# The second layer's inverse deviations computed on GpSimd

## The chip, the cores and the metric

The kernel runs on one core of one Trainium2 chip. The metric is the device time of one execution in microseconds (us). TensorE (PE) multiplies matrices, VectorE (DVE) and ScalarE (ACT) work elementwise, GpSimd (POOL) does elementwise work and issues the indirect DMAs, and SyncE (SP) issues the plain DMAs. Each engine runs its own instructions in order and waits for the others by semaphores.

## The reference, cut to what matters

```python
def _layernorm(x, axis=-1, eps=1e-05):
    m = jnp.mean(x, axis=axis, keepdims=True)
    v = jnp.var(x, axis=axis, keepdims=True)
    return (x - m) / jnp.sqrt(v + eps)

x = L0_attn_x                          # 16 x 256 x 128
xn = _layernorm(x)
s = _L0_attn_ref(xn, ...)              # softmax attention with a distance bias
g = _silu(_L0_ffn_ref(xn, ...))        # shared expert + 8 routed experts, top 2
x = x + s * g
xn = _layernorm(x)                     # the one whose deviations are concerned here
s = _L1_attn_ref(xn, ...)
g = _silu(_L1_ffn_ref(xn, ...))        # one chosen expert per batch row
x = x + s * g
```

Everything is float32.

## The kernel before

The 4096 rows of 128 values lie as 32 tiles of 128 rows; four tiles make a chunk, so there are 8 chunks c. The first layer's routed experts work on 71 units u of 128 rows, gathered from a scratch table in DRAM. Per unit, TensorE runs gate_up(u) (line 474) and down_e(u) (line 486), ScalarE the Silu gate(u) (line 1602) and the weighted output down_e(u) into YS (line 1609), VectorE picks the expert's weights in choose_w(u) (line 1126) and multiplies in hidden(u) (line 1117), and GpSimd scatters the unit's result from YS to the table yc_scratch (line 2010), one indirect DMA a unit, waiting for `s_ys`. gate_up(u) waits for hidden(u - 2), since the two score buffers in PSUM alternate from unit 36 on, and then loads a register with the expert's address. From unit 36 on the down_e matmuls of the next unit wait for ScalarE's copy of the unit before.

The order on each engine is written out by hand, as a list of calls. The second layer begins inside the expert phase for the chunks whose results are complete. For chunk c the steps are: gated(c) on ScalarE (Silu of the summed FFN, line 1712), gate_s(c) on VectorE (lines 1255 and 1257, the new x), stats1(c) (mean and variance into MV, lines 913 and 916, `s_mv1`), root1(c) on ScalarE, norm1(c) on VectorE, turn1(c) on TensorE (transpose, line 634), turn1(c) on ScalarE (line 1721), then the projection proj(c) and the rest of the layer.

root1(c) is a Sqrt over MV with eps as bias, 128x4 values into RS (line 1534), and signals `s_sd1`. norm1(c) waits for it, takes the reciprocal of RS (line 921), and scales the four tiles with it (line 924), signalling `s_xn`. ScalarE's activation functions live in table sets; a change of set shows in the trace as an ACT_TABLE_LOAD with the line of the activation behind it. Sqrt, Silu, Exp and Gelu cause such loads here.

ScalarE's order has root1(0) and root1(1) behind gate(55), root1(2) and root1(3) around down_e(68) near the end of the expert phase, root1(4) to root1(6) behind ff_down(3) of the second layer's FFN and root1(7) behind ff_down(4).

VectorE's order around chunk 0 and 1 is hidden(55), choose_w(60), norm1(0), choose_w(61), hidden(56), norm1(1), hidden(57), choose_w(62), hidden(58). TensorE's is down_e(53), turn_x(15), gate_up(57), down_e(54), turn1(0), gate_up(58), down_e(55), proj(0), down_e(56), gate_up(59), turn1(1). ScalarE's is down_e(52), gated(3), down_e(53), gate(56), turn_x(15), down_e(54), gate(57), turn1(0), gate(58), down_e(55). norm1(2) and norm1(3) follow hidden(70).

Of the kernel before, what the change touches and what calls it, by code (L numbers as in the profile page):

```python
# [11 lines left out]
ALU = mybir.AluOpType  # L12
# [5 lines left out]
NC = 8  # L18
NE = 8
NU = 71  # L20
# [3 lines left out]
EPS = 1e-5  # L24
# [50 lines left out]
def program(nc, D, out):  # L75
    with ExitStack() as ctx:
        def sb(name, shape, dt=F32):
            return ctx.enter_context(nc.sbuf_tensor(name, shape, dt))

        def sem(name):  # L80
            return ctx.enter_context(nc.semaphore(name))

        X = sb("X", [128, NT, 128])
        XA = sb("XA", [128, NT, ROW])
# [14 lines left out]
        MV = sb("MV", [128, NT, 2])  # L99
        RS = sb("RS", [128, NT])  # L100
        NM = sb("NM", [128, NT])
        SU = sb("SU", [128, NT])
        EPSB = sb("EPSB", [128, 1])
        BFC = sb("BFC", [128, 3, 256], BF16)
        RW = sb("RW", [128, 8, 32])
        RB = sb("RB", [128, 23, 8])
# [69 lines left out]
        s_hh, s_wc, s_hhe, s_hm, s_mv1, s_xn, s_attn = (sem(n) for n in (  # L176
            "h_shared", "w_chosen", "h_expert", "head_mask", "moments1", "xn", "attention"))
        s_hb, s_ctr, s_pi, s_ot, s_lt, s_neg, s_chosen = (sem(n) for n in (
            "head_weights", "centered", "pi", "attn_out", "sel_logits", "sel_negmax", "chosen"))
        s_t, s_br, s_end = sem("ffn_out"), sem("bias_rows"), sem("end")  # L180

        s_sd, s_xt, s_ft, s_f, s_prob, s_ex, s_s, s_sg, s_sh = (sem(n) for n in (
            "deviation", "xt", "ft", "f", "prob", "exp_scores", "s0", "silu_gate", "shared_out"))
        s_xg, s_sge, s_ys, s_gated, s_sd1, s_xt1, s_n2, s_w, s_a1 = (sem(n) for n in (
            "xg", "silu_expert", "ys", "gated", "deviation1", "xt1", "norm2", "w_kept", "a1"))
        s_selx, s_soft, s_px, s_wob, s_h1, s_rt, s_g1 = (sem(n) for n in (
            "sel_exp", "soft", "pi_spread", "wout_weighted", "h1", "reasoned", "end_silu"))

# [6 lines left out]
        def c_(n):  # L195
            return C[:, CW[n][0]:CW[n][1]]
# [129 lines left out]
        def _(e):  # L326
            def warm(n):

                for _ in range(n):
                    e.matmul(PS[6][:, 0:256], BFC[:, 1, 0:128], BFC[:, 1, :], start=True, stop=True)  # L330

# [20 lines left out]
            def ranks(g):  # L352
# [5 lines left out]
                else:  # L358
                    e.wait_ge(s_pos, 1)
                e.matmul(PS[2][:, 0:n], BFC[:, 0, 0:128], BFC[:, 2, 0:n], start=True, stop=True)  # L360
                e.matmul(PS[2][:, 256:256 + n], BFC[:, 1, 0:128], BFC[:, 2, 0:n], start=True, stop=True).then_inc(p_rt, 1)

# [544 lines left out]
        def _(e):  # L907
# [11 lines left out]
            def normalize(c, done):  # L919
                r = slice(4 * c, 4 * c + 4)  # L920
                e.reciprocal(RS[:, r], RS[:, r]).then_inc(s_vec, v.up())
                e.wait_ge(s_vec, v.n)
                for t in range(4 * c, 4 * c + 4):
                    m = e.tensor_scalar(XA[:, t, 0:128], X[:, t, :], MV[:, t, 0:1], RS[:, t:t + 1], ALU.subtract, ALU.mult)  # L924
                m.then_inc(done, 1)
# [13 lines left out]
            def up(j):  # L939
                e.wait_ge(p_u, j + 1)  # L940
                e.wait_ge(s_sg, j + 1)
                if j >= 3:
                    e.wait_ge(p_dn, (j - 3) // 2 + 1)
                e.tensor_tensor(HHS[:, j % 3, :], SGS[:, j % 3, :], PS[4 + 2 * (j % 2)][:, :], ALU.mult).then_inc(s_hh, 1)  # L944
# [24 lines left out]
            def top(g, p, m, i, oh):  # L969

                n, ts, r8 = routing(g)
                e8 = c_("e8").rearrange("p (e t) -> p e t", e=NE)[:, :, 0:n]

                def over_e(ap):
                    return ap[:, ts].unsqueeze(1).broadcast_to([128, NE, n])

                e.tensor_reduce(m[:, ts], te(r8[p]), AX, ALU.max).then_inc(s_vec, v.up())
                e.wait_ge(s_vec, v.n)
                e.tensor_tensor(r8[2], r8[p], over_e(m), ALU.is_equal).then_inc(s_vec, v.up())
                e.wait_ge(s_vec, v.n)  # L980
                e.tensor_tensor(r8[3], r8[2], e8, ALU.mult).then_inc(s_vec, v.up())
                e.wait_ge(s_vec, v.n)
                e.tensor_reduce(i[:, ts], te(r8[3]), AX, ALU.min).then_inc(s_vec, v.up())
                e.wait_ge(s_vec, v.n)
                e.tensor_tensor(r8[oh], e8, over_e(i), ALU.is_equal).then_inc(s_vec, v.up())
                e.wait_ge(s_vec, v.n)
# [5 lines left out]
            def second(g):  # L992
# [4 lines left out]
                top(g, 0, m2, i2, 5)  # L997
                e.tensor_tensor(BFC[:, 2, 0:8 * n].rearrange("p (e t) -> p e t", e=NE), r8[4], r8[5],
                                ALU.add).then_inc(s_mask, 1)
# [140 lines left out]
            e.wait_ge(d_c, 16)  # L1140
            e.tensor_copy(BFC[:, 0, 0:128], c_("upper")).then_inc(s_upper, 1)
            up(0)
# [93 lines left out]
            for lo in (64, 96):  # L1236
# [3 lines left out]
                m = e.tensor_copy(br[lo:128, :], both[lo:128, :])  # L1240
# [21 lines left out]
                moments(4 * c, 4, s_mv1)  # L1262

            def norm1(c):
                e.wait_ge(s_sd1, c + 1)
                normalize(c, s_xn)

            def weigh(c):
                bb = slice(2 * c, 2 * c + 2)
# [261 lines left out]
        def _(e):  # L1531
            def deviation(c, done):
                t = slice(4 * c, 4 * c + 4)
                e.activation(RS[:, t], MV[:, t, 1], ACT.Sqrt, bias=EPSB[:, :], scale=1.0).then_inc(done, 1)

# [62 lines left out]
            def gate(u):  # L1598
                e.wait_ge(p_ge, u + 1)
                if u >= 3:  # L1600
                    e.wait_ge(s_hhe, u - 2)
                e.activation(SGE[:, u % 3, :], PS[u % 3 if u < BESIDE else u % 2][:, 0:256], ACT.Silu, bias=0.0, scale=1.0).then_inc(s_sge, 1)  # L1602
# [109 lines left out]
                e.activation(four(F, c), PS[k][:, :].rearrange("p (t d) -> p t d", d=128), ACT.Silu, bias=0.0,  # L1712
                             scale=1.0).then_inc(s_gated, 1)

            def root1(c):
                e.wait_ge(s_mv1, c + 1)
                deviation(c, s_sd1)

            def turn1(c, k):
                e.wait_ge(p_x1, c + 1)  # L1720
                e.activation(tile(XT, 4 * c, 4), PS[k][:, :], ACT.Copy, bias=0.0, scale=1.0).then_inc(s_xt1, 1)
# [106 lines left out]
            gated(2, 4)  # L1828
            down_e(51)
            gate(55)  # L1830
            root1(0)
            root1(1)
            down_e(52)
            gated(3, 7)
            down_e(53)
# [35 lines left out]
            down_e(66)  # L1871
            gate(70)
            down_e(67)
            root1(2)
            down_e(68)
            root1(3)
            down_e(69)
            soft(0)
            down_e(70)
# [27 lines left out]
            ff_down(2, 0)  # L1907
            ff_up(4, 6)
            ff_down(3, 4)
            root1(4)  # L1910
            root1(5)
            root1(6)
            ff_down(4, 3)
            root1(7)
            ff_up(5, 0)
            turn1(4, 3)
            ff_up(6, 6)
# [56 lines left out]
        @block.gpsimd  # L1974
        def _(e):
            e.memset(ZB[:, :], 0.0).then_inc(s_zero, 1)
            e.wait_ge(s_zero, 1)
            e.memset(ZB[:, 128:129].bitcast(I32), NOWHERE).then_inc(s_zero, 1)
            e.memset(EPSB[:, :], EPS).then_inc(s_const, 1)
            e.memset(ONE[:, :], 1.0).then_inc(s_const, 1)  # L1980
            e.memset(BFC[:, 1, :], 1.0).then_inc(s_const, 1)
            e.memset(ROWS3[:, :], 0.0).then_inc(s_rows3, 1)
            e.wait_ge(s_rows3, 1)
            for r in (0, 64, 96):
                e.memset(ROWS3[r:r + 1, :], 1.0).then_inc(s_rows3, 1)
            e.wait_ge(s_rows3, 4)

            for c in range(CA):
                e.wait_ge(s_xa, c + 1)
                e.tensor_copy(four(XB, c), four(XA, c)).then_inc(s_xb, 1)  # L1990

            def dispatch(g):
                e.wait_ge(s_cols, g + 1)
                e.wait_ge(s_places, g + 1)
                if g == 0:
                    e.wait_ge(s_xb, CA)
                else:
                    e.wait_ge(s_xba, NC - CA)
                for t in range(4 * CA * g, 4 * CA * g + NTS[g]):
                    for s, T in ((0, XA), (1, XB)):  # L2000
                        e.indirect_dma_start(out=xs, out_offset=bass.IndirectOffsetOnAxis(ap=POS[:, s, t:t + 1], axis=0),  # L2001
                                             in_=T[:, t, :], in_offset=None, bounds_check=NE * STRIDE - 1,
                                             oob_is_err=False).then_inc(d_disp[g], 16)

            dispatch(0)
            dispatch(1)
            for u in range(NU):
                g, j = divmod(u, 4)
                e.wait_ge(s_ys, u + 1)
                e.indirect_dma_start(out=yc,  # L2010
                                     out_offset=bass.IndirectOffsetOnAxis(ap=XS[:, g % 4, j, 128:129].bitcast(U32), axis=0),
                                     in_=YS[:, u % 8, :], in_offset=None, bounds_check=NB * 128 * 4 - 1,
                                     oob_is_err=False).then_inc(d_y[u % 8], 16)


def constants():
# [56 lines left out]
```

## Time and profile before

| | us |
|---|---|
| median of 3 runs | 339.13 |
| lowest and highest run | 338.89, 342.37 |
| span of the profiled execution | 338.1 |

The profiled execution is one run of the program; its span goes from the first to the last instruction. Busy shares are averages over the whole span. In a timeline every row gives the start, the duration, the engine and line, the operation with what it writes and reads, and in brackets the idle time of the engine before it and what ended it.

### The profile page before, as it was taken

To read this page: it belongs to the slowest core of one execution; us is meant where nothing else is said; L and a number is where in the kernel's file an instruction comes from. 1 tells how busy PE (TensorE), PEld (TensorE's weight loads), DVE (VectorE), ACT (ScalarE), POOL (GpSimd) and SP (SyncE) were. 2 spreads that over 40 slices of the span, in tenths; PEclk is the share of its full clock that TensorE was granted. 3 is DMA by queue.
4 is the path that set the end of the run, shared out by engine and by line. 5 is a ranking of instruction groups with operands and counts; after the bars stand their busy time and mean duration, and the time that the engine had idled before them with its cause. 6 is when DMAs were issued, how large, how long until landed. Compare 5 with 4: busy or idle time off the path is not lost.

```text
span 338.1 us, 7770 instructions
## 1 busy us (share of the span) xinstructions
PE 312.5 (92%) x2077; PEld 259.6 (77%) x2077; DVE 208.9 (62%) x779; ACT 206.7 (61%) x504; POOL 138.5 (41%) x152
## 2 busy tenths in 40 slices
PE   7879999999999799999998899898879999989994
PEld 6657555669999799999988767688854588768793
DVE  4999792225776765556544457665365848578465
ACT  2296754348776666565654435674586768897772
POOL 2200577777777746666664434454540000000000
PEclk9999999999999999999999999999997999999999
DMA  6980023113431113333333721111006532017403
GB/s 187 294 367 4 32 66 104 56 49 87 105 95 57 48 33 89 94 92 87 103 94 108 261 65 35 55 33 33 31 7 244 120 77 57 3 32 211 133 17 109
DMA packets 29321, 31.91 MB, mean 94 GB/s; under 512 B 7120, under 2 KB 22610, under 8 KB 29152
## 3 DMA queue, kind: packets, MB, share of 16 engines
q1 hardware_dynamic: 24960, 22.97, 24.1%
q0 software_dynamic: 4320, 8.47, 7.5%
q8 instruction: 18, 0.29, 0.4%
q14 instruction: 23, 0.19, 0.2%
HBM read 19.86 MB, written 12.01 MB: 94 GB/s over the span
## 4 chain that ended last, share of the span: by engine, by line
PE 72%; DVE 11%; ACT 5%; issue 5%; SPq 2%; DMA 2%; DVEq 1%; ACTq 0%
PE PS L474 19%; PE PS L486 9%; PE PS L414 4%; PE PS L690 3%; PE PS L401 3%; PE PS L440 3%; PE PS L698 3%; PE PS L626 2%; PE PS L390 2%; PE PS L392 2%; PE PS L627 2%; PE PS L642 2%; PE PS L628 2%; DVE XA L924 2%; PE PS L454 2%
## 5 line engine op out<-in xcount | busy, mean ns | idle before, releaser
L2010 POOL DMA_INDIRECT yc_scratch<-YS,XS x71 | 71.6, 1009 | 61.1 <-ACT YS L1609 44.6
L474 PE MATMUL PS<-XG,XT 128*128 128x128 f32 x568 | 76.7, 278 | 6.9 <-issue 3.0
L474 PEld LDWEIGHTS PS<-XG,XT 128*128 128x128 f32 x568 | 69.0, 192 | 10.1 <-issue 6.3
L1126 DVE COPY XT<-WE 128x512 f32 x71 | 30.9, 435 | 38.5 <-issue 21.3
L1602 ACT ACTIVATE EP<-PS 128x256 f32<-128x256 f32 x71 | 27.0, 383 | 43.3 <-PE PS L474 42.3
L486 PE MATMUL PS<-WE,EP 128*128 x284 | 43.9, 278 | 1.9 <-ACT YS L1609 1.8
L2001 POOL DMA_INDIRECT xs_scratch<-XA,POS x32 | 31.4, 981 | 29.9 <-DVE POS L1035 20.5
L486 PEld LDWEIGHTS PS<-WE,EP 128*128 128x128 f32 x284 | 37.6, 191 | 5.9 <-issue 5.9
L1117 DVE TENSOR_TENSOR EP<-EP,PS 128x256 f32<-128x256 f32 x71 | 29.6, 417 | 18.4 <-PE PS L486 15.9
L2001 POOL DMA_INDIRECT xs_scratch<-XB,POS x32 | 31.2, 976 | 9.8 <-issue 9.8
L1609 ACT ACTIVATE YS<-PS,XS 128x128 f32<-128x128 f32 x71 | 26.0, 366 | 5.2 <-PE PS L486 2.0
L944 DVE TENSOR_TENSOR EP<-EP,PS 128x512 f32<-128x512 f32 x16 | 10.8, 684 | 17.4 <-PE PS L392 17.4
L924 DVE TENSOR_SCALAR XA<-X,MV,RS 128x128 f32<-128x128 f32 x64 | 18.8, 362 | 0.6
L1578 ACT ACTIVATE EP<-EP,NM 128x256 f32<-128x256 f32 x32 | 15.9, 500 | 4.0 <-PE PS L428 4.0
L440 PE MATMUL PS<-F,EP 128*128 128x128 f32 x128 | 16.3, 276 | 1.7 <-DVE EP L1109 1.7
L401 PEld LDWEIGHTS PS<-WB,EP 128*128 128x128 f32 x128 | 15.1, 192 | 3.3 <-DVE EP L944 2.3
L440 PEld LDWEIGHTS PS<-F,EP 128*128 128x128 f32 x128 | 15.5, 192 | 2.1 <-DVE EP L1109 1.9
L913 DVE BATCH_NORM_STATS2 ST<-X 128x6 f32<-128x128 f32 x64 | 13.7, 276 | 4.8 <-DMA X<-in_x 4.8
L1093 DVE CUSTOM_DVE_ANT_0 EP<-PS,C 128x256 f32<-128x256 f32 x32 | 12.3, 420 | 6.9 <-PE PS L414 4.2
L390 PE MATMUL PS<-XT,WB 128*128 128x512 f32 x32 | 16.5, 597 | 0.0
L401 PE MATMUL PS<-WB,EP 128*128 128x128 f32 x128 | 15.9, 277 | 0.6 <-DVE EP L944 0.6
L392 PE MATMUL PS<-XT,WB 128*128 128x512 f32 x32 | 16.3, 592 | 0.0
(190 smaller groups left out, 601.3 us busy)
## 6 DMA issues: line engine op xcount, KB each, us to landing
XS<-xs_scratch SPq DMA_DIRECT2D x71, 65.0 KB, 1.9
XB<-yc_scratch SPq DMA_DIRECT2D x16, 256.0 KB, 4.4
S<-in_w SPq DMA_DIRECT2D x13, 256.0 KB, 2.6
WE<-in_we SPq DMA_DIRECT2D x1, 3072.0 KB, 14.8
X<-in_x SPq DMA_DIRECT2D x16, 128.0 KB, 3.0
out<-X SPq DMA_DIRECT2D x16, 128.0 KB, 1.8
yc_scratch<-YS,XS POOLq DMA_INDIRECT x71, 2.3
SH<-in_w SPq DMA_DIRECT2D x3, 256.0 KB, 2.5
```

The costliest lines, as they stand in the source:

```text
L390: e.matmul(PS[k][:, :], WB[:, f * 128:(f + 1) * 128], tile(XT, 4 * c, 4), start=True, stop=True).then_inc(p_g, 1)
L401: m = e.matmul(PS[1][:, t * 128:(t + 1) * 128], HHS[:, (2 * c + f) % 3, t * 128:(t + 1) * 128], WB[:, 512 + f * 128:512 + (f + 1) * 128], ...
L440: m = e.matmul(PS[k][:, i * 128:(i + 1) * 128], PT[:, kb, j, i * 128:(i + 1) * 128], F[:, 2 * b + j, :], start=j == 0, stop=j == 1)
L474: m = e.matmul(PS[k][:, f * 128:(f + 1) * 128], WC[:, u % 4, f * 128:(f + 1) * 128], XG[:, g % 2, j * 128:(j + 1) * 128], start=True, stop ...
L486: m = e.matmul(PS[k][:, 0:128], HHE[:, u % 3, f * 128:(f + 1) * 128], WE[:, bass.ds(reg[u] + (512 + f * 128), 128)], start=f == 0, stop=f ...
L924: m = e.tensor_scalar(XA[:, t, 0:128], X[:, t, :], MV[:, t, 0:1], RS[:, t:t + 1], ALU.subtract, ALU.mult)
L1117: e.tensor_tensor(HHE[:, u % 3, :], SGE[:, u % 3, :], PS[u % 3 if u < BESIDE else u % 2][:, 256:512], ALU.mult).then_inc(s_hhe, 1)
L1126: e.tensor_copy(WC[:, u % 4, :], WE[:, bass.ds(r, 512)]).then_inc(s_wc, 1)
L1602: e.activation(SGE[:, u % 3, :], PS[u % 3 if u < BESIDE else u % 2][:, 0:256], ACT.Silu, bias=0.0, scale=1.0).then_inc(s_sge, 1)
L1609: e.activation(YS[:, u % 8, :], PS[(5, 7)[u % 2] if u < BESIDE else 5][:, 0:128], ACT.Copy, bias=0.0, scale=XS[:, g % 4, j, 129:130]).then ...
L2001: e.indirect_dma_start(out=xs, out_offset=bass.IndirectOffsetOnAxis(ap=POS[:, s, t:t + 1], axis=0), in_=T[:, t, :], in_offset=None, bounds ...
L2010: e.indirect_dma_start(out=yc, out_offset=bass.IndirectOffsetOnAxis(ap=XS[:, g % 4, j, 128:129].bitcast(U32), axis=0), in_=YS[:, u % 8, :] ...
```

## The change

The inverse deviation is computed on GpSimd as (variance + eps) to the power -0.5: an add into RS, a semaphore, a power in place. The root on ScalarE and the reciprocal on VectorE are gone. root1(0) to root1(3) stand on GpSimd behind the scatters of units 54, 55, 57 and 60, root1(4) to root1(7) behind the last scatter. norm1 waits for the power's semaphore. The orders of TensorE, VectorE and SyncE are the same otherwise. Two constants of four columns are filled at the start.

```diff
+        HALF = sb("HALF", [128, 4])
+        EPS4 = sb("EPS4", [128, 4])
...
             def norm1(c):
-                e.wait_ge(s_sd1, c + 1)
-                normalize(c, s_xn)
+                e.wait_ge(s_root, c + 1)
+                for t in range(4 * c, 4 * c + 4):
+                    m = e.tensor_scalar(XA[:, t, 0:128], X[:, t, :], MV[:, t, 0:1], RS[:, t:t + 1], ALU.subtract, ALU.mult)
+                m.then_inc(s_xn, 1)
...
-            def root1(c):
-                e.wait_ge(s_mv1, c + 1)
-                deviation(c, s_sd1)
...
             gate(55)
-            root1(0)
-            root1(1)
             down_e(52)
...
             down_e(67)
-            root1(2)
             down_e(68)
-            root1(3)
             down_e(69)
...
             ff_down(3, 4)
-            root1(4)
-            root1(5)
-            root1(6)
             ff_down(4, 3)
-            root1(7)
             ff_up(5, 0)
...
+            e.memset(HALF[:, :], -0.5)
+            e.memset(EPS4[:, :], EPS)
...
-            for u in range(NU):
+            def collected(u):
                 g, j = divmod(u, 4)
                 e.wait_ge(s_ys, u + 1)
                 e.indirect_dma_start(out=yc,
...
+            def root1(c):
+                r = RS[:, 4 * c:4 * c + 4]
+                e.wait_ge(s_mv1, c + 1)
+                e.tensor_tensor(r, MV[:, 4 * c:4 * c + 4, 1], EPS4[:, :], ALU.add).then_inc(s_var, 1)
+                e.wait_ge(s_var, c + 1)
+                e.tensor_tensor(r, r, HALF[:, :], ALU.pow).then_inc(s_root, 1)
+
+            dispatch(0)
+            dispatch(1)
+            for u in range(NU):
+                collected(u)
+                if u in (54, 55, 57, 60):
+                    root1((54, 55, 57, 60).index(u))
+            for c in range(4, NC):
+                root1(c)
```

## Rows read from the trace of the kernel before

**Rows 1.** The page: busy time, share of the span and instructions of each engine.

```profile
PE 312.5 (92%) x2077; PEld 259.6 (77%) x2077; DVE 208.9 (62%) x779; ACT 206.7 (61%) x504; POOL 138.5 (41%) x152
```

**Rows 2.** Timeline of TensorE, 213 to 223: start, duration, engine, line, operation, idle before.

```profile
213.82 0.63 PE L486 MATMUL PS<-WE,EP 128*128 x4
...
215.91 0.70 PE L486 MATMUL PS<-WE,EP 128*128 x4
216.47 0.66 PE L634 MATMUL PS<-C,XA 128*128 128x128 f32 x4
218.67 1.15 PE L474 MATMUL PS<-XG,XT 128*128 128x128 f32 x8 [1.54 <-DVE EP L1117]
...
221.72 1.15 PE L474 MATMUL PS<-XG,XT 128*128 128x128 f32 x8
```

**Rows 3.** Timeline of VectorE, 215 to 220.

```profile
215.09 0.17 DVE L921 RECIPROCAL RS<-RS 128x4 f32<-128x4 f32 x1
215.30 1.11 DVE L924 TENSOR_SCALAR XA<-X,MV,RS 128x128 f32<-128x128 f32 x4
...
217.58 0.40 DVE L1117 TENSOR_TENSOR EP<-EP,PS 128x256 f32<-128x256 f32 x1
...
218.10 1.12 DVE L924 TENSOR_SCALAR XA<-X,MV,RS 128x128 f32<-128x128 f32 x4
219.13 0.42 DVE L1117 TENSOR_TENSOR EP<-EP,PS 128x256 f32<-128x256 f32 x1
```

**Rows 4.** Timeline of GpSimd, 214 to 223.

```profile
214.27 1.04 POOL L2010 DMA_INDIRECT yc_scratch<-YS,XS  x1 [2.39 <-ACT YS L1609]
...
217.79 0.97 POOL L2010 DMA_INDIRECT yc_scratch<-YS,XS  x1 [0.38 <-issue]
221.45 1.35 POOL L2010 DMA_INDIRECT yc_scratch<-YS,XS  x1 [2.69 <-ACT YS L1609]
```

**Rows 5.** Timeline of ScalarE, 213 to 221.

```profile
213.13 0.37 ACT L1609 ACTIVATE YS<-PS,XS 128x128 f32<-128x128 f32 x1 [0.84 <-PE PS L486]
213.51 1.28 ACT L1712 ACT_TABLE_LOAD   x1
214.81 0.60 ACT L1712 ACTIVATE F<-PS 128x512 f32<-128x512 f32 x1
...
216.65 0.37 ACT L1609 ACTIVATE YS<-PS,XS 128x128 f32<-128x128 f32 x1 [0.23 <-PE PS L486]
...
220.31 0.37 ACT L1609 ACTIVATE YS<-PS,XS 128x128 f32<-128x128 f32 x1
```

**Rows 6.** Groups of ScalarE by line, whole span: count, busy time, mean ns of one.

```profile
L1534 ACT ACT_TABLE_LOAD x5 | 6.4, 1283 | 4.7 <-DVE MV L916 4.6
L1534 ACT ACTIVATE RS<-MV,EPSB 128x4 f32<-128x4 f32 x16 | 4.2, 291 | 4.7 <-DVE MV L916 4.7
```

**Rows 7.** Timelines of ScalarE (244 to 246) and TensorE (244 to 247).

```profile
244.06 1.28 ACT L1534 ACT_TABLE_LOAD   x1
...
245.56 0.35 ACT L1609 ACTIVATE YS<-PS,XS 128x128 f32<-128x128 f32 x1
...
244.29 0.71 PE L486 MATMUL PS<-WE,EP 128*128 x4
246.16 0.71 PE L486 MATMUL PS<-WE,EP 128*128 x4 [1.16 <-ACT YS L1609]
```

**Rows 8.** Timelines of GpSimd at the program's start and of VectorE at 279.

```profile
1.05 0.10 POOL L1979 MEMSET EPSB<- 128x1 f32 x1
...
278.87 0.36 DVE L916 BATCH_NORM_AGGREGATE MV<-ST 128x2 f32<-128x6 f32 x4
```

**Rows 9.** Windows: stretch, length, busy time (instructions) of the engines, granted clock, DMA.

```profile
244.00:256.00 12.00, 9.12 (x63) 7.35 (x63) 7.71 (x38) 10.58 (x28) 3.95 (x5) 1.00 0.27 82
256.00:259.40 3.40, 3.40 (x6) 1.44 (x6) 1.59 (x9) 2.39 (x5) 0.00 (x0) 0.50 0.95 347
276.00:294.00 18.00, 18.00 (x111) 15.22 (x110) 11.52 (x54) 14.32 (x38) 0.00 (x0) 1.00 0.18 44
```

More of the change, by code:

```diff
@@ L180, in program @@
         s_t, s_br, s_end = sem("ffn_out"), sem("bias_rows"), sem("end")
+        s_var, s_root = sem("variance_eps"), sem("root_inverse")
         s_sd, s_xt, s_ft, s_f, s_prob, s_ex, s_s, s_sg, s_sh = (sem(n) for n in (
             "deviation", "xt", "ft", "f", "prob", "exp_scores", "s0", "silu_gate", "shared_out"))
-        s_xg, s_sge, s_ys, s_gated, s_sd1, s_xt1, s_n2, s_w, s_a1 = (sem(n) for n in (
-            "xg", "silu_expert", "ys", "gated", "deviation1", "xt1", "norm2", "w_kept", "a1"))
+        s_xg, s_sge, s_ys, s_gated, s_xt1, s_n2, s_w, s_a1 = (sem(n) for n in (
+            "xg", "silu_expert", "ys", "gated", "xt1", "norm2", "w_kept", "a1"))
         s_selx, s_soft, s_px, s_wob, s_h1, s_rt, s_g1 = (sem(n) for n in (
@@ L2003, in dispatch @@
                                              oob_is_err=False).then_inc(d_disp[g], 16)
-            dispatch(0)
-            dispatch(1)
-            for u in range(NU):
+            def collected(u):
                 g, j = divmod(u, 4)
```

## The prediction

> **What bounds the kernel now.** I read the page first: its busy line [rows 1] shows TensorE at 92% of the span and no other engine above 62%. So a change on ScalarE, VectorE or GpSimd counts only where TensorE stands still for it, and I went to the three places where the second layer's deviations are taken. There are eight calls: root1(0) and root1(1) in the expert phase, root1(2) and root1(3) at its end, root1(4) to root1(7) in the second layer.
>
> At the first place the timelines of the four engines have to be read side by side. TensorE turns the first normalized chunk, turn1(0), at 216.47 and then stands still for 1.54 us until gate_up(58) at 218.67 [rows 2]. That wait ends with hidden(56) on VectorE, 217.58 to 217.98, and 0.69 us of semaphore and register load after it. Ahead of hidden(56) in VectorE's order stand norm1(0) (an inverse of 0.17, then four scalings in 1.11 us from 215.30) and choose_w(61) [rows 3]. So VectorE's order sets the pace here: what delays norm1(0) delays hidden(56), and with it gate_up(58).
>
> GpSimd at the same time issues the scatters [rows 4]: number 52 at 214.27, 54 at 217.79 and 55 at 221.45. The numbering comes from ScalarE's row of the output it scatters [rows 5]: down_e(52) ends at 213.50, down_e(54) at 217.02, down_e(55) at 220.68. Each scatter starts 0.77 us behind its output, so GpSimd is not behind by its own work; it waits for ScalarE, which waits for TensorE.
>
> **What is removed.** ScalarE loses eight roots, 0.29 us each, and with them the table loads around them. Line 1534 has five loads of 1.283 us, two of them in the first layer, which stay; three go [rows 6]. The loads that brought Silu back (213.51) and Gelu back (behind root1(7)) go too; Exp's load in front of soft(0) stays, since the table changes there anyway. That is 5 loads, 6.4 us, and 2.3 us of roots: 8.7 us of ScalarE. VectorE loses eight inverses of 0.17 us, with their handover 0.2 us each, 1.7 us.
>
> What of that lies on the path? At the first place, gated(3) starts 1.30 us earlier (213.51 for 214.81), but the next output, down_e(53), can't start before TensorE's matmuls for it end at 214.45, and down_e(54)'s matmuls stand behind gate_up(57); they start about 0.3 to 0.4 us earlier than 215.91 [rows 2]. I take 0.35 us earlier for scatter 54. It helps TensorE only if nothing else holds it, which is the matter of the next part. At the second place the load at 244.06 and root1(2) stand between down_e(67) and down_e(68) on ScalarE; TensorE's down_e(69) waits for the latter from 245.00 to 246.16 [rows 7]. Without them the output copy starts at 245.05 and not at 245.56: 0.5 us gained, and the load for Exp behind it keeps its place on the chain. At the third place TensorE is busy for 18.00 of the 18 us from 276 to 294 [rows 9], so both loads there and all of the VectorE wait are hidden and are worth nothing. (That cover would be gone if norm1(4) came behind the place of turn1(4) in TensorE's order; it only moves forward.) On GpSimd the last moments, those of root1(7), are there at 279.23 [rows 8], with no scatter left ahead of them, so these four roots are early: the wait of norm1(7) is 1 us from 279.2 and norm1 of three chunks stands ahead of it on VectorE.
>
> The Trainium skill has a rule that weighs more: ScalarE: Activation LUTs, section What ACT_TABLE_LOAD costs, puts a switch at about 2.66 us, a load of 1283 ns and a drain of 1380 ns behind it. The rows agree on the load and show no drain: down_e(52) ends 213.50, the load begins 213.51, the Silu begins 214.81 [rows 5]. By the page the five loads would free 13.3 us in place of 6.4.
>
> **What is added, and where.** GpSimd gets per call an add of four columns, a semaphore wait, and a power. No row shows either operation. From below, the cheapest GpSimd instruction is the memset of one column, 0.10 us [rows 8]; two of them and the waits give 0.4 us. From above, the dearest thing GpSimd does is a scatter, 0.97 us [rows 4]; two of these with 0.38 us between neighbours give 2.7 us. The operands are only four columns, nearer to the memset, but a power is more than a store: I take 1.0 us for the pair with handover, and keep 0.4 and 2.7.
>
> The position matters more than that. GpSimd runs in order, and root1(0) stands behind scatter 54. It can't begin before 218.76 - 0.35 = 218.4, and the result is there at 219.4. norm1(0) started its scalings at 215.30. So VectorE now waits with hidden(56) queued behind norm1(0), and TensorE waits in turn1(0) with gate_up(58) behind it. **First wait: 219.4 - 215.3 = +4.1 us**; gate_up(58) comes at 222.8. No deadlock: down_e(54) is ahead of turn1(0) on TensorE.
>
> root1(1) stands behind scatter 55, and that one needs down_e(55), which TensorE issues only behind gate_up(58). Before, scatter 55 came 2.78 us after gate_up(58) (221.45 - 218.67). Now: 222.8 + 2.8 = 225.55, scatter until 226.55, root until 227.55. norm1(1)'s scalings start there; hidden(57) starts 1.03 us later (218.10 to 219.13 before), takes 0.42, and gate_up(59), which waits for it, comes 0.69 us after: 229.7. Before it was at 221.72, not held by hidden(57) at all; shifted by the first wait it would be at 225.8. **Second wait: +3.9 us.** root1(2) and root1(3), behind scatters 57 and 60, are needed only near 245 and cost nothing; GpSimd's idle gaps between scatters, 2.4 and 2.7 us in two of the three rows [rows 4], take them.
>
> **The clock.** The granted clock is 1.00 nearly everywhere; it falls to 0.50, the 1.2 GHz level, for 3.4 us from 256.0, which loses 1.7 us of work [rows 9]. What went before is a stretch with TensorE busy for 9.1 of 12 us. The new stalls are emptier: between 216.5 and 222.8 nothing runs but the four transposes of turn1(0), moved to 220.5, and again nothing for some 4 us before 229.7. The old gap of 1.54 us did not lower the clock, these are three times as long. I take one such low stretch at full price behind the second wait, 1.7, and gate_up(58) once at half rate on the chain, another 0.9 (its 8 matmuls are issued over 0.89 us at full clock): **+2.6 us**, between 0 and 3.4.
>
> **Sum.** 4.1 + 3.9 - 0.5 + 2.6 = +10.1 us. On the profiled execution's span of 338.1 that is 348.2. The median of the runs, 339.13, lies 1.0 above that span, so I forecast 349.2 us. The phases behind 230 are chains of the same engines and shift as a whole; I see no slack there that gives the loss back.
>
> **Rivals.**
>
> 1. Both waits come, but the clock stays at 1.00. For it: only one drop in the whole trace, and the idle gap of 1.54 us without one. Against it: stalls of 4 and 5 us. Time: 339.1 + 7.5 = 346.6. Chance 0.17.
>
> 2. The power is slow: 2.7 us a call or more in place of 1.0, twice on the chain, +3.4: 352.6. For it: no row shows a power, and GpSimd's instruction times run from 0.10 to over 1 us. Against it: four columns. Chance 0.15. Beside this stands a rule against the change: the Trainium skill, GPSIMD Engine Reference, section Instruction dispatch, says that the first call into a freshly loaded routine pays some 6 us of code loading that no profile row shows. By it the first wait alone would be 6 us longer, 355; whether the power is such a routine no row tells.
>
> 3. The other side, no loss: ScalarE's order is the bound in more places than I see, and the whole 8.7 us freed there comes off the path against 8.0 us of waits. The point at which it decides is where more than 8.0 of the 8.7 lie on the chain and the clock holds: 339.1 + 8.0 - 8.7 = 338.4. For it: ScalarE is 61% busy and its load does hold TensorE at 244. Against it: of five loads, four lie under busy TensorE or VectorE, 0.5 us is what I find. Chance 0.05. By the page's 2.66 us a switch the five loads together would be 13.3 us and this rival would end near 332; the rows' missing drain speaks against it.
>
> 4. The change does only half of its harm: only the first wait holds, since TensorE finds work ahead of gate_up(59). Then 4.1 - 0.5 + 0.9 gives 343.6. Against it: down_e(55), proj(0) and down_e(56) are all that stands there, about 2 us, already counted. Chance 0.05.
>
> **How the numbers follow.** My forecast, with both waits and the low clock, gets 0.58. The range runs from 345.0 (rival 1 with a root of 0.4 us: 346.6 - 1.2 = 345.4, and a little) to 353.5 (rival 2 and another 0.9 of clock). Outside it are rivals 3 and 4 and about half of rival 2's longer costs, some 0.17. About 1% (3.4 us) is what a measurement of this kernel can tell from no change. Faster by over 1%: only the far end of rival 3, 0.02. Within 1%: its rest, 0.03. Slower: 0.95.
>
> **What would show it.** In the profile after: no table load for Sqrt past 20 us; two long idle times on VectorE in front of norm1's scalings, released by GpSimd, near 219 and 227; GpSimd's add and power right behind the scatters at about 218.4 and 226.5; TensorE still from about 217 to 222 and from 226 to 229.7, and a granted clock of 0.50 for a few microseconds around them; everything from 230 to 244 shifted alike; about 0.5 us less between down_e(68) and turn1(2). I am wrong if norm1(0) doesn't wait for GpSimd, if scatter 54 comes before 216, if the pair takes well over 1 us, if the clock holds through both stalls, or if the part behind 245 comes out shorter by more than a microsecond.

## The result and the profile after

| | before | after |
|---|---|---|
| median | 340.75 us (4 runs, 338.89 to 345.58) | 350.44 us (4 runs, 347.99 to 355.29) |
| span of the profiled execution | 338.1 | 346.5 |

The ratio after to before is 1.0257, 95% interval [1.016, 1.0355]: the changed kernel is slower, by an interval clear of 1. A second comparison, that of e7 below, gave 1.0306 [1.0244, 1.0369]. The medians are of all runs and the ratios of the faster ones alone, since some executions of either kernel, with a lower granted clock, take some per cent longer.

The busy line and the waits of the page after, beside [rows 1]. The waits' columns are who waited for whom, the total in us, how often, the longest.

```profile
PE 313.8 (91%) x2077; PEld 261.9 (76%) x2077; DVE 207.5 (60%) x771; ACT 198.6 (57%) x491; POOL 150.0 (43%) x170
```

```profile
POOL yc_scratch L2003 <- ACT YS L1614: 48.8, 30, 6.7
...
DVE XA L1270 <- POOL RS L2013: 11.9, 2, 7.2
```

ScalarE is 8.1 us less busy (206.7 to 198.6) and TensorE hardly more, while the span has grown by 8.4 us. The new row is VectorE's: norm1's scalings (line 1270) waited twice for the power on GpSimd (line 2013), 11.9 us in all; for the other six powers VectorE did not wait. The timelines of after show both places.

GpSimd, 215 to 229, answering [rows 4]:

```profile
215.22 0.98 POOL L2003 DMA_INDIRECT yc_scratch<-YS,XS  x1 [0.32 <-issue]
217.04 0.97 POOL L2003 DMA_INDIRECT yc_scratch<-YS,XS  x1 [0.84 <-ACT YS L1614]
218.10 0.22 POOL L2011 TENSOR_TENSOR RS<-MV,EPS 128x4 f32<-128x4 f32 x1
218.40 1.05 POOL L2013 TENSOR_TENSOR RS<-RS,HALF 128x4 f32<-128x4 f32 x1
226.11 1.05 POOL L2003 DMA_INDIRECT yc_scratch<-YS,XS  x1 [6.66 <-ACT YS L1614]
227.19 0.21 POOL L2011 TENSOR_TENSOR RS<-MV,EPS 128x4 f32<-128x4 f32 x1
227.48 1.05 POOL L2013 TENSOR_TENSOR RS<-RS,HALF 128x4 f32<-128x4 f32 x1
```

VectorE, 219 to 231, answering [rows 3]:

```profile
219.48 1.11 DVE L1270 TENSOR_SCALAR XA<-X,MV,RS 128x128 f32<-128x128 f32 x4 [4.71 <-POOL RS L2013]
220.57 0.43 DVE L1129 COPY XT<-WE 128x512 f32 x1
220.92 0.42 DVE L1120 TENSOR_TENSOR EP<-EP,PS 128x256 f32<-128x256 f32 x1
228.56 1.29 DVE L1270 TENSOR_SCALAR XA<-X,MV,RS 128x128 f32<-128x128 f32 x4 [7.23 <-POOL RS L2013]
229.59 0.42 DVE L1120 TENSOR_TENSOR EP<-EP,PS 128x256 f32<-128x256 f32 x1
```

TensorE, 212 to 237, answering [rows 2]:

```profile
212.52 1.06 PE L477 MATMUL PS<-XG,XT 128*128 128x128 f32 x8
...
220.65 1.11 PE L637 MATMUL PS<-C,XA 128*128 128x128 f32 x4 [4.79 <-DVE XA L1270]
222.03 2.07 PE L477 MATMUL PS<-XG,XT 128*128 128x128 f32 x8 [0.27 <-issue]
...
230.70 1.30 PE L477 MATMUL PS<-XG,XT 128*128 128x128 f32 x8 [4.43 <-DVE EP L1120]
...
233.50 1.77 PE L477 MATMUL PS<-XG,XT 128*128 128x128 f32 x8
...
235.99 1.06 PE L477 MATMUL PS<-XG,XT 128*128 128x128 f32 x8
```

Read them as one chain. Scatter 54 ends at 218.01, the add and the power at 219.45, the scalings begin at 219.48, turn1(0) at 220.65 when the last scaling has ended (220.59) and signalled, hidden(56) ends at 221.34, gate_up(58) begins at 222.03. It takes 2.07 us in place of 1.15, because the clock has meanwhile fallen (e6 shows it). From the output of down_e(55), which stands behind it, scatter 55 follows at 226.11, the second power ends at 228.53, hidden(57) follows at 229.59 and gate_up(59) at 230.70.

To measure where the time went, I use one stretch in every profile: from the start of gate_up(56) to the start of turn1(2). It covers the first two places of the change. Of what was moved only the first Sqrt load and the roots behind it (210.51 to 212.3 on ScalarE in before) lie ahead of it, and TensorE shows no idle time there. In before it goes from 212.93 to 248.06, in after from 212.52 to 257.99. The stages ahead of it scatter by up to 3 us between profiles (its start lies between 212.2 and 215.3, depending on the clock near the start), and so does the stage behind; the stretch itself repeats within 0.1 us wherever the kernel is the same and no matmul is added. Of before there is one profile only, so each difference from 35.13 rests on that one.

### The profile page after: what moved, and what is told of

It is laid out like the page before. It is cut to its first block, busy times and chain, and to the rows that moved or that the text cites. A ratio compares the mean times of both kernels' runs of the same rounds, so it can differ in the third digit from the quotient of the medians.

```text
span 346.5 us, 7769 instructions
## 1 busy us (share of the span) xinstructions
PE 313.8 (91%) x2077; PEld 261.9 (76%) x2077; DVE 207.5 (60%) x771; ACT 198.6 (57%) x491; POOL 150.0 (43%) x170
## 4 chain that ended last, share of the span: by engine, by line
PE 71%; DVE 12%; ACT 4%; issue 4%; SPq 2%; DMA 2%; POOL 1%; DVEq 1%; POOLq 0%; ACTq 0%
PE PS L477 19%; PE PS L489 9%; PE PS L417 4%; PE PS L693 4%; PE PS L404 3%; PE PS L443 3%; PE PS L701 3%; PE PS L393 2%; PE PS L395 2%; PE PS L629 2%; PE PS L631 2%; PE PS L630 2%; PE PS L645 2%; PE PS L684 2%; PE PS L457 2%
## 5 line engine op out<-in xcount | busy, mean ns | idle before, releaser
L477 PE MATMUL PS<-XG,XT 128*128 128x128 f32 x568 | 78.3, 282 | 10.1 <-DVE EP L1120 5.0
L477 PEld LDWEIGHTS PS<-XG,XT 128*128 128x128 f32 x568 | 70.7, 196 | 13.2 <-issue 6.3
L489 PE MATMUL PS<-WE,EP 128*128 x284 | 44.7, 281 | 1.3 <-ACT YS L1614 1.3
L489 PEld LDWEIGHTS PS<-WE,EP 128*128 128x128 f32 x284 | 38.5, 195 | 5.1 <-issue 5.1
L1614 ACT ACTIVATE YS<-PS,XS 128x128 f32<-128x128 f32 x71 | 26.0, 366 | 10.3 <-PE PS L489 7.1
L1270 DVE TENSOR_SCALAR XA<-X,MV,RS 128x128 f32<-128x128 f32 x32 | 9.2, 356 | 11.9 <-POOL RS L2013 11.9
## 6 DMA issues: line engine op xcount, KB each, us to landing
XB<-yc_scratch SPq DMA_DIRECT2D x16, 256.0 KB, 4.5
S<-in_w SPq DMA_DIRECT2D x13, 256.0 KB, 2.6
SH<-in_w SPq DMA_DIRECT2D x3, 256.0 KB, 2.6
```

Source lines behind the costliest of these rows:

```text
L477: m = e.matmul(PS[k][:, f * 128:(f + 1) * 128], WC[:, u % 4, f * 128:(f + 1) * 128], XG[:, g % 2, j * 128:(j + 1) * 128], start=True, stop ...
L489: m = e.matmul(PS[k][:, 0:128], HHE[:, u % 3, f * 128:(f + 1) * 128], WE[:, bass.ds(reg[u] + (512 + f * 128), 128)], start=f == 0, stop=f ...
L1614: e.activation(YS[:, u % 8, :], PS[(5, 7)[u % 2] if u < BESIDE else 5][:, 0:128], ACT.Copy, bias=0.0, scale=XS[:, g % 4, j, 129:130]).then ...
```

## The experiments

Their results in one table. The stretch is start of gate_up(56) to start of turn1(2) in the profile; the ratio is of timed runs against the kernel before beside it.

| run | roots of chunks 0 to 3 | stretch, us | against before | ratio [95%] |
|---|---|---|---|---|
| before | ScalarE | 248.06 - 212.93 = 35.13 | | |
| after | behind 54, 55, 57, 60 | 257.99 - 212.52 = 45.47 | +10.3 | 1.0257 [1.016, 1.0355] |
| e7, after again | the same | 257.75 - 212.30 = 45.45 | +10.3 | 1.0306 [1.0244, 1.0369] |
| e1, early | behind 51, 52, 54, 60 | 247.00 - 212.69 = 34.31 | -0.8 | 0.9941 [0.9901, 0.998] |
| e8, early again | the same | 249.34 - 215.01 = 34.33 | -0.8 | 0.9986 [0.9932, 1.004] |
| e9, early, third | the same | 249.51 - 215.26 = 34.25 | -0.9 | 0.9969 [0.9932, 1.0006] |
| e2, first wait alone | 54, 54, 57, 60 | 252.90 - 212.19 = 40.71 | +5.6 | 1.0127 [1.0092, 1.0162] |
| e3, second wait alone | 51, 55, 57, 60 | 253.24 - 213.14 = 40.10 | +5.0 | 1.0093 [1.0062, 1.0124] |
| e4, multiplication | as after | 257.58 - 213.78 = 43.80 | +8.7 | 1.0253 [1.0156, 1.035] |
| e5, Identity on ScalarE | ScalarE | 249.24 - 214.99 = 34.25 | -0.9 | 0.9943 [0.99, 0.9985] |
| e6, waits filled | as after | 254.93 - 212.42 = 42.51 | +7.4 | 1.0231 [1.0148, 1.0314] |
| e10, filled again | as after | 257.17 - 214.46 = 42.71 | +7.6 | 1.0246 [1.0188, 1.0304] |

**e1, e8, e9: the place on GpSimd.**

```diff
-                if u in (54, 55, 57, 60):
-                    root1((54, 55, 57, 60).index(u))
+                for c in range(4):
+                    if (51, 52, 54, 60)[c] == u:
+                        root1(c)
```

> The four early roots stand behind scatters 51, 52, 54 and 60 in place of 54, 55, 57 and 60; everything else as in the changed kernel. Theory (the two waits are made by the place on GpSimd, not by the operation): root1(0) is done near 213.5, two microseconds before norm1(0) wants it, root1(1) near 217, one before norm1(1). Both waits of VectorE for GpSimd (4.7 and 7.2 us in the changed kernel) vanish, the freed table loads stay freed, and the span is that of the kernel before less 0.5 us, 337 to 338; with the clock falling once as before, or 336 if it doesn't. Rival (the power's 1.05 us on GpSimd and its handover are the cost wherever it stands, or GpSimd falls behind with its scatters): 340 or more.

The timelines of GpSimd and of VectorE in e1:

```profile
210.15 1.48 POOL L2003 DMA_INDIRECT yc_scratch<-YS,XS  x1 [2.05 <-ACT YS L1614]
211.72 0.22 POOL L2011 TENSOR_TENSOR RS<-MV,EPS 128x4 f32<-128x4 f32 x1
212.03 1.05 POOL L2013 TENSOR_TENSOR RS<-RS,HALF 128x4 f32<-128x4 f32 x1
...
215.41 1.04 POOL L2013 TENSOR_TENSOR RS<-RS,HALF 128x4 f32<-128x4 f32 x1
```

```profile
214.85 1.11 DVE L1270 TENSOR_SCALAR XA<-X,MV,RS 128x128 f32<-128x128 f32 x4
...
217.40 1.11 DVE L1270 TENSOR_SCALAR XA<-X,MV,RS 128x128 f32<-128x128 f32 x4
```

The first power is done at 213.08, 1.8 us before norm1(0) wants it, the second at 216.45, 1 us before norm1(1). No idle time stands in front of line 1270 any more, and the 10.3 us of the stretch become -0.8. The operations, their number and their engines are those of the changed kernel; only the place of three of them differs. So the loss is the place. The theory had a whole span of 337 to 338, or 336; it was 335.8.

> The version with the roots behind scatters 51, 52, 54 and 60, to be set beside the run that has only the gain. Theory (GpSimd's early roots are free): the same time as that one within 0.3%, and less than the kernel before by 0.3 to 0.7%. Rival (they still cost GpSimd or VectorE something): slower than the run with Identity by 1 us or more.

> The early places once more, since its two timings against the kernel before gave 0.994 and 0.999. Theory (0.8 us of the expert phase are gained, the rest is the clock's scatter): a ratio of 0.997 to 0.998; the stretch from gate_up(56) to turn1(2) at 34.3 us against 35.1 before. Rival (no gain that the whole time shows): 1.00 or more.

The stretch repeated to 0.1 us. In the whole time e8 missed its theory: 0.9986 and a median of 340.56 against 339.46 for the run with Identity (e5) in the same comparison, which is the 1 us that the rival named. The intervals of the two overlap ([0.9932, 1.004] and [0.99, 0.9985]) and their stretches differ by 0.1 us, so the whole time neither shows nor excludes a small cost elsewhere. Of the whole time only the first of three comparisons has an interval clear of 1; the three ratios average 0.9965, a gain of 1.2 us that agrees in sign and size with the stretch's 0.8. It is the fastest version by the stretch, and by the whole time it is not shown to be faster than the kernel before by more than a few tenths of a per cent.

**e2 and e3: the two waits apart.** The same edit with (54, 54, 57, 60) and with (51, 55, 57, 60).

> root1(0) and root1(1) both stand behind scatter 54, the other two as in the changed kernel. Theory of two waits in a chain: only the first is left, longer by one root on GpSimd for norm1(1), which then stands ahead of hidden(57) but behind hidden(56). The second wait, 7.2 us long on VectorE, goes; gate_up(59) comes about 4 us earlier than in the changed kernel (230.7), span 342 to 343. Rival (one wait would have been as long in all, the second only shares its time): 346 as in the changed kernel.

> root1(0) stands behind scatter 51, the other three as in the changed kernel, so that only root1(1) is late. Theory: the first wait is gone, gate_up(58) at 218.3; scatter 55 then ends near 222.2, the root near 223.5, norm1(1), hidden(57) and gate_up(59) at about 225.8 in place of 221.7: 4 us longer than with both early, span 341 to 342. Rival (the second wait exists only in the wake of the first): 338.

TensorE in e2, then in e3:

```profile
220.34 0.70 PE L637 MATMUL PS<-C,XA 128*128 128x128 f32 x4 [4.80 <-DVE XA L1270]
221.70 2.07 PE L477 MATMUL PS<-XG,XT 128*128 128x128 f32 x8 [0.67 <-DVE EP L1120]
...
226.98 1.38 PE L477 MATMUL PS<-XG,XT 128*128 128x128 f32 x8
```

```profile
218.60 1.15 PE L477 MATMUL PS<-XG,XT 128*128 128x128 f32 x8 [1.47 <-DVE EP L1120]
...
225.88 1.89 PE L477 MATMUL PS<-XG,XT 128*128 128x128 f32 x8 [4.32 <-DVE EP L1120]
```

In e2 gate_up(59) comes at 226.98 without a wait of its own, in e3 gate_up(58) comes at 218.60 as before and gate_up(59) waits 4.3 us. Measured against the early version (34.3), the first wait alone costs 6.4 us (with two pairs on GpSimd behind scatter 54) and the second alone 5.8, each with its share of the low clock; together they cost 11.2, a little less than the 12.2 of their sum. Both rivals fell: the second wait exists without the first, and it isn't the first one's time told twice. The spans were 340.1 and 341.4 for 342 to 343 and 341 to 342 expected.

**e4: the power itself.**

```diff
-                e.tensor_tensor(r, r, HALF[:, :], ALU.pow).then_inc(s_root, 1)
+                e.tensor_tensor(r, r, HALF[:, :], ALU.mult).then_inc(s_root, 1)
```

> The places are those of the changed kernel, the power is replaced by a multiplication on the same operands (the inverse deviations are left out, so the normalized values are others). Theory: the power takes 1.05 us where the add takes 0.22; it stands twice on the chain, so the span is 1.7 us shorter than the changed kernel's 346.5, 344.8. Rival (the power's cost is the larger part of the loss): the span comes back to about 340. Rival (the power's length is hidden): 346.5.

GpSimd in e4:

```profile
218.29 0.97 POOL L2003 DMA_INDIRECT yc_scratch<-YS,XS  x1 [0.84 <-ACT YS L1614]
219.37 0.21 POOL L2011 TENSOR_TENSOR RS<-MV,EPS 128x4 f32<-128x4 f32 x1
219.66 0.20 POOL L2013 TENSOR_TENSOR RS<-RS,HALF 128x4 f32<-128x4 f32 x1
```

The multiplication takes 0.20 us, the power 1.05. The stretch is 1.7 us shorter, twice the difference of 0.85 as the theory had it. The ratio of the whole time, 1.0253, can't be told from the changed kernel's; the stretch can. So what the power takes beyond a multiplication is a sixth of the 10.3 us. The span was 345.6 for 344.8 expected; its stretch began 1.3 us later than in the changed kernel's profile, and the clock was low once more at 258.

**e5: the gain alone.** In the kernel before, root1 for the second layer as

```diff
-                deviation(c, s_sd1)
+                t = slice(4 * c, 4 * c + 4)
+                e.activation(RS[:, t], MV[:, t, 1], ACT.Identity, bias=EPSB[:, :], scale=1.0).then_inc(s_sd1, 1)
```

> The kernel before, with the second layer's roots on ScalarE at their old places, but as Identity in place of Sqrt, so that no table has to be changed for them (the root is left out, the normalized values are others). This is the change's gain alone: five table loads gone, nothing added. Theory: 0.5 us at the end of the expert phase and nothing elsewhere, so a span of 337.6 where the kernel before has 338.1. Rival (ScalarE's 6.4 us of loads lie on the path): 332. With the roots early on GpSimd the span was 335.8; if that is the same gain, this run shows 336 too, the part beyond 0.5 being the clock.

The stretch is 0.9 us shorter than before, the same as in the early version with its roots on GpSimd (34.25 against 34.31, 34.33, 34.25). TensorE in e5, gate_up(58) and the down_e(69) that waited 1.16 us before:

```profile
220.46 1.15 PE L474 MATMUL PS<-XG,XT 128*128 128x128 f32 x8 [1.03 <-DVE EP L1117]
...
247.34 0.71 PE L486 MATMUL PS<-WE,EP 128*128 x4 [0.65 <-ACT YS L1609]
```

Counted from gate_up(56), gate_up(58) comes at 5.47 us for 5.74, so about 0.3 us of the gain arise at the first place; the shorter wait at the second gives 0.5. So two things are shown for the stretch. The three loads that stand in it or just ahead of it (210.51, 213.51 and 244.06, 3.8 us, with the roots behind them) are worth 0.9 us. The other two lie behind it, under a busy TensorE [rows 9]. And roots that come early enough on GpSimd cost nothing beside it. The whole time agrees in sign: 0.9943 is 1.9 us, and its interval ends at 3.4 us, short of the loads' 6.4. The expected 0.5 us was too small. The run's profile fell into a run whose clock was low near the start, so its span of 339.7 isn't compared.

**e6 and e10: the clock.** In the changed kernel, small matmuls into a bank of PSUM, the memory that TensorE writes to, that is overwritten later, in front of the two waits of TensorE:

```diff
             def turn1(c, k, free=None, n=0):
+                if c == 0:
+                    when(free, n)
+                    for _ in range(38):
+                        e.matmul(PS[k][:, 0:256], BFC[:, 1, 0:128], BFC[:, 1, :], start=True, stop=True)
                 e.wait_ge(s_xn, c + 1)
...
             down_e(56)
+            e.wait_ge(s_gated, 3)
+            for _ in range(34):
+                e.matmul(PS[4][:, 0:256], BFC[:, 1, 0:128], BFC[:, 1, :], start=True, stop=True)
             gate_up(59)
```

> The changed kernel, with 38 small bf16 matmuls put in front of TensorE's wait for norm1(0) and 34 in front of gate_up(59), about 4.1 and 3.7 us of work whose result is overwritten, so that TensorE isn't idle in the two waits. Theory of the clock: it stays at 1.00 through 216 to 236, gate_up(58) takes 1.15 us and not 2.07 and gate_up(60) 0.9 and not 1.6; gate_up(61) comes 2.5 us earlier than at 235.99, span 344 (if the clock falls once near 260 as in the kernel before, 345.7). Rival (the low clock is not on the chain, VectorE and GpSimd are): 346.5.

> The changed kernel with the small matmuls in the two waits once more. Theory of the clock: the stretch from gate_up(56) to turn1(2) takes 42.5 us as in the first look where the changed kernel has 45.5, and the ratio against the kernel before is 1.021 to 1.024, against 1.026 to 1.031. Rival: the first look was chance, 45 us and 1.03.

Windows of the changed kernel, then of e6: stretch, length, busy us of PE, PEld, DVE, ACT, POOL, granted clock, DMA share, GB/s.

```profile
216.00:224.00 8.00, 3.08 (x13) 2.69 (x14) 1.85 (x6) 1.14 (x3) 2.43 (x4) 0.62 0.16 41
224.00:236.00 12.00, 7.57 (x44) 6.78 (x44) 5.50 (x20) 4.21 (x13) 4.50 (x6) 0.83 0.03 11
```

```profile
216.00:224.00 8.00, 6.63 (x54) 5.31 (x52) 1.85 (x6) 1.78 (x5) 2.32 (x4) 1.00 0.16 41
224.00:236.00 12.00, 11.26 (x93) 9.95 (x93) 6.94 (x26) 5.51 (x18) 6.55 (x8) 1.00 0.04 13
```

TensorE in e6:

```profile
215.59 4.31 PE L637 MATMUL PS<-BFC 128*128 128x256 bf16 x38
220.55 0.66 PE L641 MATMUL PS<-C,XA 128*128 128x128 f32 x4 [0.65 <-DVE XA L1277]
221.93 1.15 PE L477 MATMUL PS<-XG,XT 128*128 128x128 f32 x8 [0.72 <-DVE EP L1127]
...
229.34 1.15 PE L477 MATMUL PS<-XG,XT 128*128 128x128 f32 x8 [0.74 <-DVE EP L1127]
```

The added matmuls end at 219.90 (the second lot at 228.59), ahead of what TensorE waits for, so they lengthen neither wait. The waits for GpSimd are still there (4.7 and 5.9 us on VectorE), but gate_up(58) takes 1.15 us and gate_up(59) follows 7.4 us behind it and not 8.7. The stretch is 2.8 to 3.0 us shorter than the changed kernel's (42.51 and 42.71 for 45.47): that is the clock's share, and what is left, +7.4 and +7.6, is the two waits less the gain. The whole time moved the same way but less (1.0231 and 1.0246 against 1.0257 and 1.0306), with intervals that overlap. So the clock's part is shown in the stretch, and it isn't settled in the whole time: e10's 1.0246 lies just above the 1.021 to 1.024 expected, and e6's span, 342.7, under the 344, since no low clock came behind the stretch either.

**e7: the changed kernel again.**

> The changed kernel itself, beside the others on one chip. Every theory: as in its first profile, a span of 346 to 347, with two waits of VectorE for GpSimd of 4.7 and 7.2 us; what differs from run to run is where the granted clock falls.

The waits were 11.9 us in all and 7.2 at most, the stretch 45.45 us, the span 344.9, all but the last as in the first profile. The span is 1.1 us under the range expected, with gate_up(56) 0.2 us earlier and the stage behind turn1(2) 1.4 us shorter than in the first profile.

## Why the prediction was right, step by step

**The loss and its size.** Forecast was 349.2 us, measured 350.44; the forecast's sum was +10.1, the stretch shows +10.3, the spans +8.4, the medians of the same comparison +9.7 (340.75 to 350.44), and the two ratios 8.8 and 10.4. The forecast's own ratio, 349.2 to 339.13, is 1.030.

**The first wait.** The scalings of norm1(0) were to start at 219.4 and started at 219.48, but that agreement is luck. The whole stage lay 0.4 us earlier in this profile (gate_up(56) at 212.52 for 212.93), which hides that the pair on GpSimd was longer than I took. Counted from gate_up(56), scatter 54 moved forward by 0.34 us (4.52 for 4.86), as the 0.35 forecast, and the scalings came 4.6 us later (6.96 for 2.37), for 4.1 forecast. The pair of GpSimd operations with handover took 1.47 us (218.01 to 219.48) and not 1.0: I had put the power nearer to the memset [rows 8] than to the scatter, and it is as long as a scatter. (The scatter wasn't the dearest instruction at 0.97 either: [rows 4] has 1.04 and 1.35.) Taken by the letter, my sign of being wrong, a pair that takes well over 1 us, came true; it cost 0.4 to 0.5 us a call and left the two waits as forecast. Behind norm1(0) I shifted all of the old chain, and that was too much: from the start of the scalings to the start of hidden(56) before is 2.28 us [rows 3], after 1.44. The 0.52 us of idle time in front of choose_w(61), which loads a register there, and its slow copy (0.72, now 0.43) were no longer there. In e1 and e3, where norm1(0) doesn't wait, idle time stands there too (0.76 and 0.73); that the preparation runs while VectorE waits is my reading, which no run tests. Counted from gate_up(56), gate_up(58) came at 9.51 us for 5.74: +3.8, for +4.1 forecast.

**The second wait.** Counted likewise, gate_up(59) came at 18.18 us for 8.79, +9.4 in all, so +5.6 for the second wait with the clock's part on its chain, where I had 3.9 + 0.9. The missing 0.8 lies in two terms: from gate_up(58) to scatter 55 it took 4.08 us (222.03 to 226.11), 1.3 more than before and not 0.9, since down_e(55)'s matmuls ran at half rate too; and the second pair on GpSimd took 1.40 and not 1.0. e6, with the clock at 1.00, separates them: gate_up(59) came at 16.92 there, so the wait alone is +4.4 and the clock's part ahead of it 1.3. Rival 4, the first wait alone at +4.5, fell with this second wait, which e3 shows by itself.

**The clock.** Two low stretches, near 217.9 to 224.7 and 231.6 to 235.0, the first longer than I took. Behind gate_up(59) it cost 1.6 us (gate_up(61) is +11.0 from gate_up(56), after +9.4), for 1.7 forecast. e6 and e10 put the whole at 2.8 to 3.0 for 2.6 forecast, and the waits without it at +7.4 to +7.6, where rival 1, the same with the clock held, had +7.5. That rival described e6, not the changed kernel.

**The gain.** From gate_up(61) to turn1(2) the stretch is 0.7 us shorter (235.99 to 257.99, before 225.38 to 248.06), for 0.5 forecast; e5 gives 0.9 over the whole stretch, of which I had put the 0.3 at the first place at nothing. TensorE's waits before the last two down_e show it: 1.16 us [rows 7] and 0.65 us before, and in after

```profile
254.73 0.71 PE L489 MATMUL PS<-WE,EP 128*128 x4
256.08 0.71 PE L489 MATMUL PS<-WE,EP 128*128 x4 [0.65 <-ACT YS L1614]
257.44 0.71 PE L489 MATMUL PS<-WE,EP 128*128 x4 [0.65 <-ACT YS L1614]
```

The 1.16 is gone and the Exp load keeps its place, as worked out. Rival 3 fell with e5: of the 8.7 us that ScalarE is spared, 0.9 us show in the stretch and 1.9 us, at most 3.4, in the whole time. And the rule of 2.66 us a switch that stood beside it (the Trainium skill, ScalarE: Activation LUTs, section What ACT_TABLE_LOAD costs) is not borne out by any row here: the wait shrank by 0.51 us, as the load of 1.28 without a drain gives it.

**The slow power.** Rival 2 had 2.7 us a call with the handover; it took 1.40 to 1.47, and the first call was no longer than the second (1.05 and 1.05 us). The code load of some 6 us that stood beside it (the Trainium skill, GPSIMD Engine Reference, section Instruction dispatch) does not show in the first power of any profile.

**What I didn't see.** First, the low clock in before at 256.0, 3.4 us long [rows 9], isn't there in after:

```profile
266.00:270.00 4.00, 4.00 (x12) 1.71 (x12) 2.60 (x16) 2.79 (x8) 0.00 (x0) 1.00 0.85 314
```

The add-up matmuls that took 2.03 us there took 1.10 here, so the part behind turn1(2) is 88.5 us long for 90.0. With the 0.4 us by which the stretch began earlier, that is why the spans differ by 8.4 and not by 10.3. I had shifted this stage as a whole. Whether the fall moves with the phase in which the stretch ends is open: in e1, e5, e8 and e9, whose stretch is about as long as in before, the first add-up matmuls were slow too (1.46 to 1.70 us), in e2, e3, e6, e7 and e10 they were not, and in e4 the clock was low at 258 instead; no run was made to tell why. Second, I added 1.0 us for what lies around the span, by setting one profile's span against the median of other runs. A run of before that is listed with both has 338.15 us for a span of 336.4, one of after 348.56 for 346.5: 1.8 and 2.1. By 348.2 + 2 my sum would have been 350.2. So the median came out near by luck in part: the sum on the span was 1.7 too high, the allowance 1.1 too low, and the profiled execution (348.56) was itself 1.9 us faster than the median.

## What to carry to other kernels

An instruction moved to an idle engine takes on that engine's order: ask what stands ahead of it there and what that waits for, before asking how long it runs. Here three of the same calls, three scatters earlier, turned 1.03 into 0.997. Where the instruction ahead waits for the very chain that the moved one feeds, each call costs a round trip through all the engines, here 3.8 us and 4.4 us at full clock. Idle time of TensorE is also paid a second time when the clock falls, here with 2.8 to 3.0 us; measure that apart by filling the wait, and judge small changes by a stretch between two fixed instructions, which repeated to 0.1 us where whole runs scattered by 10.

## What the runs showed of the hardware

- A power of 128x4 float32 on GpSimd took 1.05 us, an add 0.22 and a multiplication 0.20 of the same shape; the pair with its semaphores and handover 1.40 to 1.47. Not always: two of the eight calls in after, at 276.6 and 278.9, had adds of 0.55 and 0.56 and powers of 1.49 and 1.46, as had two in e1; why is open.
- In after the granted clock fell to 0.50 about 2.1 us after TensorE had gone idle (idle from 215.9, low from 217.9); in before a gap of 1.54 us at the same place had not lowered it [rows 2]. It was back at 1.00 near 224.7, fell again at 231.6, 0.9 us after work had begun again behind a second idle time of 4.4 us, and was back at 235.0. So a low stretch can begin after the wait is over.
